# Weighted expert rows added by the scatter into two tables of one row per token

**Profiler page.** How to read it: one execution, slowest core, us unless ns; L and a number is a source line. 1 busy time by engine, 2 the same in 40 slices (tenths; PEclk the granted TensorE clock), 3 DMA queues, 4 the chain that set the end, 5 groups by cost and what they waited for, 6 DMA issues and landing times.

```text
span 474.6 us, 8385 instructions
## 1 busy us (share of the span) xinstructions
PE 395.9 (83%) x2515; PEld 348.9 (74%) x2515; DVE 345.3 (73%) x735; ACT 193.0 (41%) x466; POOL 214.3 (45%) x204
## 2 busy tenths in 40 slices
PE   1999996779999999999996777897988889988810
PEld 0788884679998898988884567796877788887700
DVE  6999999367778898888967899977965543443437
ACT  2211121334455563655644353244943444544400
POOL 4299995032423231332311200053787777777520
PEclk9999998989999999999999787899989999999965
DMA  4342203464355252510107170029322233323267
GB/s 144 133 135 68 84 31 77 104 156 112 81 115 113 49 115 52 118 36 0 41 5 301 44 256 0 1 65 400 114 69 87 91 102 100 77 67 83 56 211 231
DMA packets 39715, 48.92 MB, mean 103 GB/s; under 512 B 22172, under 2 KB 30751, under 8 KB 39424
## 3 DMA queue, kind: packets, MB, share of 16 engines
q1 hardware_dynamic: 35168, 38.10, 27.7%
q0 software_dynamic: 4512, 10.37, 7.5%
HBM read 29.57 MB, written 8.26 MB: 80 GB/s over the span
## 4 chain that ended last, share of the span: by engine, by line
PE 44%; DVE 19%; issue 6%; POOL 5%; DMA 4%; ACT 2%; DVEq 0%; SPq 0%; ACTq 0%; POOLq 0%
PE ps_outT L1508 4%; PE ps_scores L1486 4%; PE ps_scores L124 3%; PE ps_y L124 2%; PE ps_scores L125 2%; PE ps_scores L126 2%; DMA expert_rows<-rows_out,row_target 2%; PE ps_y L125 2%; PE ps_y L126 2%; PE ps_x_scores L124 2%; PE ps_probsT L1496 2%; DMA ranked_rows<-expert_rows 2%; DVE probabilities L1151 2%; DVE row_max L1147 2%; PE ps_x_out L1539 2%
## 5 line engine op out<-in xcount | busy, mean ns | idle before, releaser
L860 POOL TENSOR_TENSOR probabilities<-probabilities,row_inv 128x512 f32<-128x512 f32 x32 | 33.4, 1044 | 113.1 <-DVE row_inv L1159 113.1
L914 POOL DMA_INDIRECT expert_rows<-rows_out,row_target x47 | 50.4, 1072 | 25.1 <-issue 12.8
L933 ACT ACTIVATE probabilities<-probabilities 128x512 f32<-128x512 f32 x32 | 20.2, 631 | 64.8 <-DVE probabilities L1151 64.8
L124 PE MATMUL ps_y<-wo_hi,out_T_hi 128*128 128x256 f32 x128 | 40.2, 314 | 0.0
L908 POOL DMA_INDIRECT rows_in<-token_rows,row_source x17 | 19.1, 1124 | 44.3 <-DVE row_source L1409 39.4
L125 PE MATMUL ps_y<-wo_lo,out_T_hi 128*128 128x256 f32 x128 | 36.1, 282 | 0.0
L126 PE MATMUL ps_y<-wo_hi,out_T_lo 128*128 128x256 f32 x128 | 36.0, 281 | 0.0
L1486 PEld LDWEIGHTS ps_scores<-k_blocks,q_tile 128*128 128x128 f32 x256 | 34.8, 197 | 1.7
L1147 DVE TENSOR_REDUCE row_max<-ps_scores 128x8 f32<-128x512 f32 x32 | 21.9, 685 | 18.2 <-PE ps_scores L1486 18.0
L1508 PE MATMUL ps_outT<-probs_T,v_blocks 128*128 128x256 f32 x128 | 33.8, 386 | 1.3 <-DVE out_T_lo L1128 1.3
L1486 PE MATMUL ps_scores<-k_blocks,q_tile 128*128 128x128 f32 x256 | 34.6, 279 | 0.0
(11 more groups left out here) (305 smaller groups left out, 1301.9 us busy)
## 6 DMA issues: line engine op xcount, KB each, us to landing
expert_raw<-in_experts SPq DMA_DIRECT2D x16, 608.0 KB, 7.1
q_tile<-q_rotated SPq DMA_DIRECT2D x64, 128.0 KB, 2.4
ranked_rows<-expert_rows SPq DMA_DIRECT2D x4, 1024.0 KB, 7.0
w_raw<-in_wqk SPq DMA_DIRECT2D x10, 256.0 KB, 2.8
v<-in_wo SPq DMA_DIRECT2D x2, 1024.0 KB, 5.3
k_blocks<-k_rotated SPq DMA_DIRECT2D x64, 32.0 KB, 1.9
v_blocks<-v SPq DMA_DIRECT2D x32, 64.0 KB, 2.2
x<-in_x SPq DMA_DIRECT2D x4, 256.0 KB, 3.6
```

The costliest lines, as they stand in the source:

```text
L124: pe.matmul(out, w[0][w_sl], x[0][x_sl], start=first, stop=False)
L860: nc.gpsimd.tensor_tensor(e, e, bc(ri[:, q % 4, :], 2, SEQ), ALU.mult).then_inc(s_norm, 1)
L914: nc.gpsimd.indirect_dma_start(out=rows, out_offset=bass.IndirectOffsetOnAxis(ap=dst_i[:, b:b + 1], axis=0), in_=yb[:, b % 3, :], in_offse ...
L933: nc.scalar.activation(EX[:, q % 4, :, :], EX[:, q % 4, :, :], ACT.Exp, scale=SCALE).then_inc(s_exp, 1)
```

**Old kernel.**

- median of 3 runs: 478.2 us (477.07 to 480.09)
- the profiled execution's own time: 476.38 us
- its span: 474.6 us
- PE busy: 395.9 us, 83%
- PE weight load busy: 348.9 us, 74%
- DVE busy: 345.3 us, 73%
- ACT busy: 193.0 us, 41%
- POOL busy: 214.3 us, 45%
- scatters (L914, POOL): 47, 1,072 ns each
- expert blocks, first scatter to last: 333.5 to 453.7 us
- mean DMA rate over the span: 103 GB/s

**Task.**

```python
w = jnp.take_along_axis(original_scores, idx, axis=1)   # idx: the 4 experts of each token
w = w / jnp.sum(w, axis=-1, keepdims=True)
cw = jnp.zeros((T, E), x.dtype).at[jnp.arange(T)[:, None], idx].add(w)
h = jax.nn.silu(jnp.einsum('td,edh->teh', xf, w1)) * jnp.einsum('td,edh->teh', xf, w3)
y = jnp.einsum('teh,ehd,te->td', h, w2, cw)
z = jax.nn.silu(xf @ sw1) * (xf @ sw3) @ sw2
return (y + z).reshape(b, s, d)
```

**Patch.** The weights of the four ranks are computed before the blocks and looked up for each place of each block by a second one-hot product (32 matmuls on a high and a low part). ScalarE multiplies each row by its weight as it copies it from PSUM. There are two tables of 1,024 + 128 rows, cleared by DMA at the start of the stage. Blocks alternate between them, and the scatter adds (`compute_op=ALU.add`) to the row of the token. A place without a row has weight 0 and goes to one of the 128 spare rows. A scatter waits for the one before it in the same table to have landed. At the end each table is loaded in two halves and added to x. The loads of experts 8 to 11 wait for the second lookup, whose operands use their place.

The diff, cut to its core:

```diff
...
@@ -611,6 +612,10 @@
         left = late("g_left", [P, NT, E])
         wide = late("g_wide", [P, E, E])
         rank = late("g_rank", [P, NT, E])
+        after[0] = com.base + 4 * 8192
+        hotw = late("g_block_weights", [P, NT * TOPK, 2, NBC], F32R)
+        after[0] = com.base + 4 * 8192
+        hotw_raw = late("g_block_weights_raw", [P, NT * TOPK, 2, NBC])[:, :, 1, :]
         xns = [QR[:, 0, 2, :].rearrange("p (t d) -> p t d", d=D),
               QR[:, 0, 3, 2 * D:4 * D].rearrange("p (t d) -> p t d", d=D), xn_last[:]]
...
@@ -649,6 +654,7 @@
         logits = ps_m[:, 0:NT * E]
         counts = ps_m[:, NT * E:(2 * NT + 1) * E].rearrange("p (t e) -> p t e", e=E)
         inverse = ps_m[:, (2 * NT + 1) * E:(2 * NT + 1) * E + NBC]
+        row_weights = ps_m[:, (2 * NT + 1) * E + NBC:(2 * NT + 1) * E + 3 * NBC]
         s_scores = k.sem("p2_scores")
         s_max = k.sem("p2_max")
...
@@ -826,6 +838,9 @@
                 sp.dma_start(tab[tiles.start * P:tiles.stop * P, :].rearrange("(t p) d -> p t d", p=P), xns[g]
                              ).then_inc(com.s_tab, 16)
+            sp.wait_ge(s_zero, 1)
+            for r in range(2):
+                sp.dma_start(rows[r].rearrange("(t p) d -> p t d", p=P), bc(yb[:, 0, :], 1, NT + 1)).then_inc(s_clear, 16)
             send(0)
             send(1)
             sp.wait_ge(x_norm, NT)
@@ -834,21 +849,20 @@
                 expert(e)
             send(2)
             sp.wait_ge(com.s_tab, 48)
-            for j in range(3):
-                sp.wait_ge(b_in[j], 16)
+            sp.wait_ge(s_wps, 1)
             for e in range(8, 12):
                 expert(e)
             sp.wait_ge(f_down, NT)
             for e in range(12, E):
                 expert(e)
-            for r in range(TOPK):
-                landed = NB - (TOPK - 1) + r
-                for j in range(3):
-                    sp.wait_ge(b_out[j], 16 * len(range(j, landed, 3)))
-                sp.dma_start(YL[:, r, :, :], rows[r * T:(r + 1) * T, :].rearrange("(t p) d -> p t d", p=P)
-                             ).then_inc(s_yl[r], 16)
+            for r in (1, 0):
+                sp.wait_ge(b_out[r], 16 * len(range(r, NB, 2)))
+                for q in range(2):
+                    part = slice(q * HALF, (q + 1) * HALF)
+                    sp.dma_start(YL[:, r, 4 * q:4 * q + 4, :], rows[r][part, :].rearrange("(t p) d -> p t d", p=P)
+                                 ).then_inc(s_yl[r][q], 16)
             for q in range(4):
-                sp.wait_ge(s_fin, (TOPK - 1) * NT + 2 * (q + 1))
+                sp.wait_ge(s_fin, NT + 2 * (q + 1))
                 sp.dma_start(out_d[:, 2 * q:2 * q + 2, :], X[:, 2 * q:2 * q + 2, :]).then_inc(s_out, 16)
             sp.wait_ge(s_out, 64)
...
@@ -911,16 +926,18 @@
             def rows_out(b):
                 pool.wait_ge(b_y, b + 1)
+                if b >= 2:
+                    pool.wait_ge(b_out[b % 2], 16 * (b // 2))
                 nc.gpsimd.indirect_dma_start(
-                    out=rows, out_offset=bass.IndirectOffsetOnAxis(ap=dst_i[:, b:b + 1], axis=0),
-                    in_=yb[:, b % 3, :], in_offset=None, bounds_check=TOPK * T - 1, oob_is_err=False
-                ).then_inc(b_out[b % 3], 16)
+                    out=rows[b % 2], out_offset=bass.IndirectOffsetOnAxis(ap=dst_i[:, b:b + 1], axis=0),
+                    in_=yb[:, b % 3, :], in_offset=None, compute_op=ALU.add).then_inc(b_out[b % 2], 16)
             pool.wait_ge(com.s_tab, 48)
             pool.wait_ge(s_src, 1)
             for b in range(ring):
                 rows_in(b)
             pool.wait_ge(s_dst, 1)
+            pool.wait_ge(s_clear, 32)
             for b in range(NB):
                 rows_out(b)
                 if b + ring < NB:
@@ -1069,6 +1086,9 @@
                 if i:
                     z_high(i - 1)
                     expert_high(nc, act, com, i)
+                if i == 6:
+                    act.wait_ge(s_hotw, 1)
+                    nc.scalar.copy(hotw[:, :, 0, :], hotw_raw).then_inc(s_hotw_hi, 1)
             z_high(NT - 1)
             def x_high(b):
@@ -1089,9 +1109,12 @@
             def rows_ready(b):
                 act.wait_ge(f_down, NT + b + 1)
+                if b == 0:
+                    act.wait_ge(s_clear, 32)
+                    act.wait_ge(s_wrow, 1)
                 if b >= 3:
-                    act.wait_ge(b_out[b % 3], 16 * (b // 3))
-                nc.scalar.copy(yb[:, b % 3, :], ps_b[b % 2][:, 0:D]).then_inc(b_y, 1)
+                    act.wait_ge(b_out[(b - 3) % 2], 16 * ((b - 3) // 2 + 1))
+                nc.scalar.mul(yb[:, b % 3, :], ps_b[b % 2][:, 0:D], wrow[:, b:b + 1]).then_inc(b_y, 1)
             x_high(0)
             x_high(1)
@@ -1407,8 +1430,10 @@
             dve.wait_ge(s_inverse, 1)
             then(nc.vector.tensor_scalar(src_i[:, 0, :], inverse, 1.0, None, ALU.subtract))
             nc.vector.tensor_scalar(src_i[:, 1, :], src_i[:, 0, :], T - 1, None, ALU.bitwise_and).then_inc(s_src, 1)
-            then(nc.vector.tensor_scalar(empty[:], inverse, 0.0, float(2 * TOPK * T), ALU.is_equal, ALU.mult))
-            nc.vector.scalar_tensor_tensor(dst_i[:], inverse, 1.0, empty[:], ALU.subtract, ALU.add).then_inc(s_dst, 1)
+            dve.wait_ge(s_src, 1)
+            then(nc.vector.tensor_copy(wrow[:], src_i[:, 1, :]))
+            then(nc.vector.tensor_scalar(empty[:], inverse, 0.0, token[:, 0:1], ALU.is_equal, ALU.mult))
+            nc.vector.tensor_tensor(dst_i[:], wrow[:], empty[:], ALU.add).then_inc(s_dst, 1)
             z_tile(4)
             half = (NB + 1) // 2
             for n in (range(0, half), range(half, NB)):
@@ -1419,12 +1444,27 @@
                 then(nc.vector.tensor_reduce(owner[:, n.start:n.stop], x, AX.X, ALU.add))
             nc.vector.tensor_scalar(owner_i[:], owner[:], float(-SLOT), float(E * SLOT), ALU.mult, ALU.add
                                     ).then_inc(s_owner, 1)
+            then(nc.vector.tensor_tensor(by_rank, oh[:], bc(sc[:], 2, TOPK), ALU.mult))
+            then(nc.vector.tensor_reduce(wk[:], by_rank, AX.X, ALU.add))
+            then(nc.vector.tensor_reduce(wsum[:, 0, :], wk[:], AX.X, ALU.add))
+            then(nc.vector.reciprocal(wsum[:, 1, :], wsum[:, 0, :]))
+            then(nc.vector.tensor_tensor(wk[:], wk[:], bc(wsum[:, 1, :], 2, TOPK), ALU.mult))
+            nc.vector.scalar_tensor_tensor(hotw_raw, as_f32(hot), 0.0,
+                                           bc(wk[:].rearrange("p t k -> p (t k)"), 2, NBC), ALU.is_gt, ALU.mult
+                                           ).then_inc(s_hotw, 1)
             z_tile(5)
+            dve.wait_ge(s_hotw_hi, 1)
+            nc.vector.tensor_tensor(hotw[:, :, 1, :], hotw_raw, as_f32(hotw[:, :, 0, :]), ALU.subtract
+                                    ).then_inc(s_hotw_lo, 1)
             weight_low(1)
             z_tile(6)
             weight_low(2)
             z_tile(7)
             z_added(NT - 1)
+            dve.wait_ge(s_dst, 1)
+            dve.wait_ge(s_wps, 1)
+            then(nc.vector.tensor_copy(empty[:], row_weights[:, NBC:2 * NBC]))
+            nc.vector.tensor_tensor(wrow[:], row_weights[:, 0:NBC], empty[:], ALU.add).then_inc(s_wrow, 1)
             def gated(b):
                 dve.wait_ge(f_silu, NT + b + 1)
@@ -1457,19 +1497,12 @@
                     x_low(i + 2)
                 if DVE_FIRST + i < E:
                     weight_low(DVE_FIRST + i)
-                if i == E:
-                    then(nc.vector.tensor_tensor(by_rank, oh[:], bc(sc[:], 2, TOPK), ALU.mult))
-                    then(nc.vector.tensor_reduce(wk[:], by_rank, AX.X, ALU.add))
-                    then(nc.vector.tensor_reduce(wsum[:, 0, :], wk[:], AX.X, ALU.add))
-                    then(nc.vector.reciprocal(wsum[:, 1, :], wsum[:, 0, :]))
-                    then(nc.vector.tensor_tensor(wk[:], wk[:], bc(wsum[:, 1, :], 2, TOPK), ALU.mult))
-            for r in range(TOPK):
+            for n, r in enumerate((1, 0)):
                 for t in range(NT):
-                    dve.wait_ge(s_yl[r], 16)
-                    if r:
-                        dve.wait_ge(s_fin, (r - 1) * NT + t + 1)
-                    nc.vector.scalar_tensor_tensor(X[:, t, :], YL[:, r, t, :], wk[:, t, r:r + 1], X[:, t, :],
-                                                   ALU.mult, ALU.add).then_inc(s_fin, 1)
+                    dve.wait_ge(s_yl[r][t // 4], 16)
+                    if n:
+                        dve.wait_ge(s_fin, t + 1)
+                    nc.vector.tensor_tensor(X[:, t, :], YL[:, r, t, :], X[:, t, :], ALU.add).then_inc(s_fin, 1)
         @block.tensor
         def _(pe):
@@ -1743,6 +1776,12 @@
             z_second(NT - 2)
             z_transposed(NT - 1)
             z_second(NT - 1)
+            pe.wait_ge(s_hotw_lo, 1)
+            for n in range(NT * TOPK):
+                last = nc.tensor.matmul(row_weights, com.onehot[:, n // TOPK, n % TOPK, :],
```

(23 more changed lines are left out.)

**Effect.** The kernel now needs 7.0% more time.

The changed kernel took 511.0 us (median of 4 runs, 509.07 to 512.88) against 477.6 us before (now the median of 4 runs; that of the first 3 was 478.2 us): ratio 1.0704, 95% interval 1.0657 to 1.0751. The profiled execution took 512.4 us with a span of 510.2 us.

A forecast was written before the change was run, and what follows sets the result against it. The prediction took GpSimd as full in the expert blocks, with TensorE close behind, at about 2.6 us per block. From 478.2 us, +6 (lookup), -7 (tail) and +8 (adding scatter) gave about 485 us, range 471 to 503.

The forecast's parts named there:

- What bounds the loop: Expert blocks: GpSimd's scatter, gather and 0.30 us gaps fill nearly all the time; with TensorE close behind, about 2.6 us per block.
- The price of adding: Block loop: an adding scatter costs the full GpSimd an estimated 0.2 us more on each of 47, +8 us.
- The wait for the scatter before last: Block loop: two blocks give 5.2 us, a plain scatter landed in 3.20 us, so the wait mostly fits.
- The lookup ahead of the blocks: Before the blocks: two VectorE passes about 1.8 us each, 32 matmuls 3.5 us, small operations about 2 us; net +6 us.
- The tail: After the last scatter: the 8.4 us table load falls to about 4, 24 queued additions to 8; together -7 us.
- The other side: Whole kernel: near 473 us if adding costs GpSimd nothing more and most lookup hides; chance 0.27 of over 1% faster.

**Why the prediction was wrong.**

The direction was forecast, slower, but 485 us (471 to 503) against a measured 511.0 us. The main cause of the slowdown is the adding scatter: GpSimd takes 1.59 us to issue it and 1.01 us for the plain one, in a loop in which GpSimd was already the engine without slack. With `compute_op` alone dropped from the changed kernel it took 480.0 us, 31 us less; with adding alone put into the kernel before, it took 497.4 us, 21.6 us more. In the profiles the change added 35.6 us where 7 us were forecast: 16.6 us of the miss lie in the loop, 10.5 us ahead of it and 1.5 us in the tail.

- **What bounds the loop.** The prediction said that GpSimd is full, one scatter and one gather per block with gaps of 0.30 us, at 2.6 us per block, and that TensorE close behind sets the cadence with it. The first is right: after the change a block is 1.59 + 0.99 + 0.61 = 3.19 us, and nothing else on GpSimd slowed down. TensorE had no part in the slower cadence: it is busy for about 15 us of 20, where it was 17.3 to 18.2 us.
- **The price of adding, the step that failed most.** It took 0.2 us more per scatter, a guess with no row behind it, and so +8 us (47 times 0.2 us is 9.4 us, so the sum was short of its own guess as well). Measured: 0.58 us more per issue, and +24.6 us between first and last scatter, of which adding alone, put into the kernel before, makes 20.9 us (120.2 to 141.1 us). The mechanism was right and the term was sized at a third. With a full engine, 47 pieces multiply each tenth of a microsecond into 4.7 us; where no row had the price, the range should have been wider on that side. The Trainium skill, page "DMA: Bandwidth & Descriptors", section "SWDGE vs HWDGE vs iDMA", says that accumulating in a DMA can only be issued from GpSimd, where software writes the descriptors. The traces agree with the place of the cost: it is GpSimd's busy time that grew, from 50.4 to 75.8 us over the 47 scatters.
- **The wait for the scatter before last.** The prediction said that it mostly fits in two blocks. Right: with four tables in turn, so that a scatter waits for the fourth before it, the cadence stayed 3.19 us and the kernel took 508.1 us, ratio 1.0650 (1.0589 to 1.0710) against 1.0704 (1.0657 to 1.0751). Between first and last scatter it cost 3.0 us, at the end, when no gathers are left between the scatters.
- **The lookup ahead of the blocks, mis-sized too.** It took +6 us; the first scatter came 16.5 us later, and without the lookup the kernel took 496.8 us, 13.0 us less by the ratios. The two VectorE passes were priced well (1.77 and 1.76 us against 1.8). Two things were missed. They stand in one dependent chain with ScalarE's 1.48 us copy, ahead of the remaining tiles of the shared expert. And TensorE idles in it, once for 3.31 us, and its granted clock, 1.00 from 310 to 320 us, was 0.50 (1.2 instead of 2.4 GHz) from 325 to 345 us; the 32 matmuls took 6.71 us instead of the 3.5 us that came from a row at the faster clock, and the other work of this stretch was slowed too. Without the lookup the same wait was 1.16 us and the clock stayed at 1.00. The Trainium skill, page "TensorE: Matmul & The Clock Gate", section "What's actually happening", has the half rate as the default that activity releases. The trace agrees in that the clock fell in the 5 us in which TensorE came out of that wait of 3.31 us. When it came back differed between executions: with one of the 32 matmuls left, it was back (0.94 at 325 to 330 us) ahead of the place where the two kernels first differ on TensorE.
- **The tail.** -7 us forecast, -5.5 us found. The load that the end waits for fell from 8.41 to 3.99 us as said, and what follows it, with fewer additions, from 9.1 to 5.7 us. But that load was issued 5.8 us after the last scatter, which took 5.76 us to land, and 3.4 us after it before. With the plain scatter in the changed kernel the tail is 13.2 us instead of 20.9 us, so the saving itself was seen rightly, and adding, with 15.4 us, takes 2.2 us of it back.
- **The other side.** Near 473 us was named for the case that adding costs GpSimd nothing more and most of the lookup hides. With the plain scatter and no lookup the kernel took 471.1 us, so the size of the gain was seen rightly; neither condition held for the change itself.

**What to carry to other kernels.**

Find the engine that has no slack in the loop before asking what a DMA feature saves elsewhere: here 5.5 us in the tail were bought with 0.58 us on each of 47 issues of the one full engine. A new form of an instruction on such an engine is worth timing by itself, since a single trace row decides. Preparatory work that makes TensorE wait can cost twice, when the clock falls: time the matmuls behind a gap at the lower clock.

**What the runs showed of the hardware.**

- An indirect scatter of 128 rows of 1 KB took GpSimd 0.99 us plain, 1.01 us with the bounds check and 1.59 us adding (medians; the first few take longer), in every kernel that had the form. Adding with the bounds check was 1.59 us as well. From issue to landing it took 2.6 us plain and 3.8 us adding (medians of the changed kernel without and with `compute_op`), and the packets of the software queue doubled. That queue with the adding scatter, and then with the plain one, on the pages of the changed kernel and of the one that writes:

```profile
q0 software_dynamic: 9024, 12.33, 15.2%
```

```profile
q0 software_dynamic: 4512, 12.33, 8.5%
```

- The last adding scatter took 5.76 us to land, where the loads of the other table had been issued at 495.8 us, 1.0 us after it. That the loads delayed it was not tested. In the kernel without the lookup they were issued 1.3 us after it, and it landed in 4.07 us.
- Gathers and scatters of GpSimd took up to twice their time, 2.0 instead of 1.0 us, in the first blocks, while VectorE and ScalarE split the experts' weights. It is so in the kernel before too; what of that work does it was not tested.
